# Two convolution layers on eight cores: side sums moved ahead of the taps, ScalarE's product moved ahead of the transposed copy, the last turns reordered

## The chip, the cores and the metric

One Trainium2 chip, all 8 cores, each with its own program and four of the 32 images. The metric is the device time of the slowest core in microseconds. TensorE is PE, VectorE is DVE, ScalarE is ACT, GpSimd is POOL, and SP is the queue that issues every DMA.

## What is computed

Two residual layers on x of shape (32, 64, 128, 128), both behind a group norm over pairs of channels:

```python
# layer 0: 3x3 convolution of signs with signs
x = x + conv3x3(sign(gn(x)), sign(w0))
# layer 1
h = einsum('oc,bchw->bohw', w_in, gn(x))                 # 64 -> 256 channels
h = irfft2(rfft2(h in 8x8 patches) * fft_params)         # real gains per channel and frequency
h = depthwise conv3x3(h, w_dw)
x1, x2 = split(h, 2, axis=1)
x = x + einsum('oc,bchw->bohw', w_out, gelu(x1) * x2)
```

## The kernel before, in words

A core's four images (B = 4) are cut into 16 strips of eight rows, 64 strips in all (N). Channels and row parities fill the 128 partitions. One loop runs over turns t = 0 to 67, written once for each engine, and software-pipelined by hand. In turn t:

- PE turns strip t+1 into pixel-major form (`turn`, L645), takes it to the 8x8 spectrum (`spectrum`, L651), mixes strip t with w_in in two halves q (`mix`, L664), and takes strip t-1 back to pixels in four pieces (`pixels(t-1, q, c)`, L673, half q, channel half c). `start_taps` (L682) does the first tap columns of the depthwise convolution of strip t-3 for channel half 0 (two of three columns; all three from strip 60, TAIL, on). `project` (L707) applies w_out to strip t-4, and `conv` (L631 to L637) is layer 0 for strip t+19, until turn 44.
- DVE adds the other taps in ten operations of 128x1024 (L851), ordered by the string "BBBBBABABA": B is channel half 1 in `sums[1]`, A is half 0 in `sums[0]`. The last B goes into `second`, the last A into `gate`. Between them stand the moments of layer 0's result (L802, until turn 45), their aggregation (L808) and the small statistics of `spread_part` (L812 to L816).
- ACT evacuates: `seed` (L511) writes the first B tap of strip t-3 into `sums[1]` once DVE has emptied it, then come `gelu` (L526), `copy_mixed` (L478), `keep_pixels` (L489), `keep_turned` (L459), `keep_spectrum` (L469, L471), `keep_projection` (L538), `multiply` (the product of the last B tap, L516), `keep_conv` (L455), a strip pair's sum (`stat_part`, L421) or sign (`sign_part`, L449).
- POOL does `join` (product + second, L376), `gate_part` (L382), `frame` (the gains, L369, twice), `residual` (L386) and `conv_part` (L390).
- SP copies rows of `plane` to `band` for PE's taps, stores results and loads x.

Order on each engine is the order of the code. Two PSUM banks set much of it. `side` is one bank shared by seven kinds of use: M (mean of the signs), S0 and S1 (own mean and own variance of a batch, L611), T (turn), D (spectrum), P (project) and C (conv). They take it in one order, numbered by `bank_uses`: PE waits in `side_bank(use)` until the use before has been read (`side_free`). `fresh` is one bank for the pieces of `pixels`: each waits for ACT's L489 of the piece before (`kept`).

M comes up in turns 11 and 27. S0 and S1 both come up in turns 14, 30 and 46: S0's matmul stands on PE behind the spectrum, DVE reads it, S1's matmul stands at the end of the turn, ACT reads it (L435), and POOL makes the scale from it (L357 to L362) ahead of the next turn's spectrum. Once per batch DVE aggregates at the head of that turn.

At the start eight strip pairs are summed on ACT, PE averages them with the matrix `average` (part of `sq`, loaded whole with one DMA ahead of w0), PE makes the gains (L725) as soon as the last small weight has landed, and then 16 convolutions run back to back through four banks (`first_conv`). DVE adds each to x (L857) and takes moments.

At the end, turns 60 to 67, the spectrum and mix drop out. The turn of PE at t = 64 is pixels(63, 0, 0), start_taps(61), pixels(63, 0, 1), pixels(63, 1, 0), project(60), pixels(63, 1, 1). From strip 61 on `start_taps` waits for `gelu` of the strip before (L523), which reads `sums[0]` itself.

## Time and profile before

| what | value |
|---|---|
| time, median of 3 runs | 987.66 us (986.98 to 1039.88) |
| the profiled execution's own time | 987.73 us |
| its span, slowest core (5) | 985.9 us |
| spans of the eight cores | 981.0 to 985.9 us |
| PE busy | 919.1 us (93%) |
| DVE busy | 842.7 us (85%) |
| POOL busy | 723.3 us (73%) |
| ACT busy | 695.4 us (71%) |

The span runs from the first to the last instruction of a core; 1.8 us of the time lie around it. A turn is counted here from its first L664 matmul on PE to the next turn's. All times in rows are microseconds from the span's start on core 5.

### The profile page before, as it was taken

Reading aid. Unit: us, or ns where it says so; the run is one execution under the profiler, and the core shown is the slowest. Engines: PE = TensorE matmul, PEld = TensorE weight load, DVE = VectorE, ACT = ScalarE, POOL = GpSimd, SP = SyncE. Lnnn points to the kernel's source line nnn. Section 1 sums busy time; section 2 is a strip of 40 time slices with the busy share of each in tenths; the row PEclk is TensorE's granted clock in tenths of the full one; section 3 lists DMA queues with packets and bytes.
Section 4 is the critical chain, followed back from the end, with each engine's and each line's share of the span. In section 5 each row is a group of like instructions: output and inputs, shape, how many; then the busy total and the mean of one; then the engine's idle time right before and its main releaser. Section 6 shows DMA issues by size and latency. Waiting matters only on the chain.

```text
span 985.9 us, 18673 instructions; the slowest of 8 cores (981.0 to 985.9 us)
## 1 busy us (share of the span) xinstructions
PE 919.1 (93%) x6814; PEld 530.0 (54%) x6814; DVE 842.7 (85%) x753; ACT 695.4 (71%) x1018; POOL 723.3 (73%) x379
## 2 busy tenths in 40 slices
PE   0889999999999999999999999999999999999975
PEld 0246555555556555655555565556555555566521
DVE  0563999989889998998889999999999999999866
ACT  3735877877687778777767777777677777777632
POOL 0002688878888898888789888988788888888752
PEclk9999999999999999999999999999999999999977
DMA  9908667877677888576667665575566666665651
GB/s 195 220 3 187 139 154 171 187 163 164 154 165 163 175 188 176 129 166 147 138 140 172 150 148 133 124 159 134 118 144 153 152 141 148 140 151 133 141 136 33
DMA packets 123550, 146.24 MB, mean 148 GB/s; under 512 B 16500, under 2 KB 98628, under 8 KB 123460
## 3 DMA queue, kind: packets, MB, share of 16 engines
q1 hardware_dynamic: 123460, 145.04, 66.2%
q8 instruction: 56, 0.92, 0.4%
q14 instruction: 34, 0.28, 0.1%
HBM read 25.96 MB, written 16.78 MB: 43 GB/s over the span
## 4 chain that ended last, share of the span: by engine, by line
POOL 64%; issue 21%; PE 9%; SPq 2%; DVE 1%; ACT 1%; DMA 1%; POOLq 0%; ACTq 0%; DVEq 0%
POOL filtered L369 22%; POOL second L376 14%; POOL gate L382 14%; POOL X L386 8%; POOL X L390 6%; PE sums L682 2%; PE fresh L673 2%; SPq L304 2%; PE sums L635 1%; PE sums L631 1%; PE mixed_h L664 1%; DVE sums L851 1%; DMA w_band_sb<-in_w_band 1%; PE side L651 0%; PE side L707 0%
## 5 line engine op out<-in xcount | busy, mean ns | idle before, releaser
L851 DVE SCALAR_TENSOR_TENSOR sums<-plane,w_dw_sb,sums 128x1024 f32<-128x1024 f32 (+1 forms) x510 | 632.0, 1273 | 85.1 <-ACT sums L511 76.7
L673 PEld LDWEIGHTS fresh<-sq,filtered 128*128 128x128 f32 x2048 | 247.8, 191 | 99.8 <-issue 93.8
L673 PE MATMUL fresh<-sq,filtered 128*128 128x128 f32 x2048 | 294.6, 287 | 4.6 <-ACT plane L489 3.8
L369 POOL TENSOR_TENSOR filtered<-copied_h,gains 128x1024 f32<-128x1024 f32 x122 | 289.7, 2374 | 4.2 <-PE fresh L673 2.5
L682 PE MATMUL sums<-band,diagonals 96*32 96x512 f32 x2064 | 241.0, 609 | 11.8 <-DVE gate L851 5.6
L489 ACT COPY plane<-fresh 128x512 f32<-128x512 f32 x256 | 151.1, 590 | 61.1 <-PE fresh L673 51.8
L386 POOL TENSOR_TENSOR X<-projected,X 128x512 f32<-128x512 f32 x63 | 81.0, 1286 | 147.2 <-ACT projected L538 147.2
L382 POOL TENSOR_TENSOR gate<-second,gate 128x1024 f32<-128x1024 f32 x63 | 148.8, 2361 | 10.0 <-ACT gate L526 0.8
L376 POOL TENSOR_TENSOR second<-product,second 128x1024 f32<-128x1024 f32 x63 | 150.6, 2391 | 0.9 <-ACT product L516 0.9
L664 PE MATMUL mixed_h<-w_in_sb,spectra 64*128 64x256 f32 x1024 | 145.2, 402 | 1.0 <-DVE filtered L826 1.0
L478 ACT COPY copied_h<-mixed_h 128x1024 f32<-128x1024 f32 x122 | 122.8, 1006 | 32.8 <-PE mixed_h L664 32.8
L682 PEld LDWEIGHTS sums<-band,diagonals 96*32 96x32 f32 x2064 | 61.6, 111 | 143.3 <-issue 122.7
L664 PEld LDWEIGHTS mixed_h<-w_in_sb,spectra 64*128 64x128 f32 x1024 | 88.2, 186 | 38.4 <-issue 29.5
L459 ACT COPY turned<-side 128x512 f32<-128x512 f32 x64 | 37.5, 586 | 88.8 <-PE side L645 88.8
L851 DVE SCALAR_TENSOR_TENSOR second<-plane,w_dw_sb,sums 128x1024 f32<-128x1024 f32 (+1 forms) x65 | 81.7, 1259 | 0.1
L390 POOL TENSOR_TENSOR X<-from_side,X 128x512 f32<-128x512 f32 x45 | 58.3, 1295 | 30.5 <-ACT from_side L455 30.5
L851 DVE SCALAR_TENSOR_TENSOR gate<-plane,w_dw_sb,sums 128x1024 f32<-128x1024 f32 x60 | 76.5, 1275 | 0.0
L516 ACT ACTIVATE product<-plane,w_dw_sb 128x1024 f32<-128x1024 f32 x64 | 73.7, 1152 | 0.0
L707 PE MATMUL side<-gate,w_out_sb 128*64 128x512 f32 x252 | 68.8, 624 | 3.6 <-POOL gate L382 1.7
L511 ACT ACTIVATE sums<-plane,w_dw_sb 128x1024 f32<-128x1024 f32 x64 | 71.5, 1117 | 0.6 <-DVE second L851 0.2
L538 ACT COPY projected<-side 128x512 f32<-128x512 f32 x63 | 36.9, 586 | 46.6 <-PE side L707 46.6
L651 PE MATMUL side<-sq,turned 128*128 128x128 f32 x512 | 67.8, 275 | 0.2 <-ACT stat L435 0.2
(82 smaller groups left out, 709.7 us busy)
## 6 DMA issues: line engine op xcount, KB each, us to landing
band<-plane SPq DMA_DIRECT2D x768, 130.0 KB, 2.5
X<-in_x SPq DMA_DIRECT2D x64, 256.0 KB, 5.8
result<-X SPq DMA_DIRECT2D x126, 128.0 KB, 2.5
stat_x<-in_x SPq DMA_DIRECT2D x32, 256.0 KB, 6.7
filtered<-in_w SPq DMA_DIRECT2D x1, 288.0 KB, 7.2
sq<-in_square SPq DMA_DIRECT2D x1, 256.0 KB, 7.0
result<-X SPq DMA_DIRECT2D x4, 64.0 KB, 2.1
w_in_sb<-in_w_in SPq DMA_DIRECT2D x1, 128.0 KB
```

The costliest lines, as they stand in the source:

```text
L369: nc.gpsimd.tensor_tensor(filtered[:, u % UNITS, :, :], copied_h[:, u % 2, :, :], gains[:, :].unsqueeze(1).broadcast_to([128, 4, 2 * HID]) ...
L376: nc.gpsimd.tensor_tensor(second[:, :, :], product[:, :, :], second[:, :, :], ALU.add).then_inc(joined, 1)
L382: nc.gpsimd.tensor_tensor(g, flat(second[:, :, :]), g, ALU.mult).then_inc(gated, 1)
L386: nc.gpsimd.tensor_tensor(flat(strip_x(n)), projected[:, :], flat(strip_x(n)), ALU.add).then_inc(result_done, 1)
L390: nc.gpsimd.tensor_tensor(flat(strip_x(m)), from_side[:, :], flat(strip_x(m)), ALU.add).then_inc(x1_done, 1)
L478: nc.scalar.copy(copied_h[:, u % 2].rearrange("p a b -> p (a b)"), mixed_h[:, :, :, :].rearrange("p a b c -> p (a b c)")).then_inc(copied, 1)
L489: nc.scalar.copy(plane[:, c, top:top + 4, 1:W + 1], fresh[:, :, :]).then_inc(kept, 1)
L516: nc.scalar.activation(product[:, :, :], window(n, 1, ADDED_TAP, 0, PS), ACT.Copy, scale=w_dw_sb[:, 1, ADDED_TAP:ADDED_TAP + 1]).then_inc( ...
L664: last = nc.tensor.matmul(mixed_h[:, p, i, :], spectra[64 * p:64 * p + 64, n % 2, 2 * q + i, :], w_in_sb[64 * p:64 * p + 64, :], start=Tru ...
L673: last = nc.tensor.matmul(fresh[:, r, :], filtered[:, u % UNITS, 2 * (r % 2) + r // 2, HID * c:HID * c + HID], to_pixels, start=True, stop ...
L682: last = nc.tensor.matmul(rows[QUAD * g:QUAD * g + QUAD], diagonals[0:3 * QUAD, 4 * dx + g, :], band[0:3 * QUAD, n % BAND_RING, g, 4 * q:4 ...
L851: nc.vector.scalar_tensor_tensor(out=goes, in0=window(n, c, tap, row, rows), scalar=w_dw_sb[:, c, tap:tap + 1], in1=there, op0=ALU.mult, o ...
```

## The change

Five things change; no operation of the loop is added or taken away.

1. Side sums. M, S0 and S1 move on PE from behind the spectrum (S1: from the end of the turn) to the place just ahead of `start_taps`, and ahead of T in the order of the bank. S0 and S1 are split over two turns: DVE aggregates in turn 13 (29, 45) behind the moments, S0 is in turn 14 (30, 46) and S1 in turn 15 (31, 47). DVE's small statistics stand behind the moments instead of behind the sixth tap; ACT's readings of M and S1 stand ahead of `keep_turned`; POOL's three small operations stand behind `join`.
2. ACT's `multiply(t - 3)` moves from behind the last `keep_pixels` to ahead of `keep_turned`, so its wait for `joined` is now for POOL's L376 of the same turn.
3. Tail. At t = 64 `start_taps(61)` moves behind pixels(63, 1, 1).
4. Waits that another wait already implies are dropped on PE: `signed` in conv, `x1_ready` in turn, `side_free` for the second half and `copied` for the first half of mix, `framed` for the second pixels of a half, `band_in` for the second half of the taps.
5. Start. `average` is loaded alone and first; `ident` and the two transform matrices come last. ACT averages before it takes the signs of w0, and PE's gains matmul and DVE's diagonals and gains move behind the fourth convolution.

```diff
-WEIGHT_LOADS = 6
+WEIGHT_LOADS = 8
@@ side_work, bank_uses
-    if (t + 2) % STRIPS == 0 and t + 2 < N:
-        out["spread"] = (t + 2) // STRIPS
+    for name, ahead in (("together", 3), ("spread_mean", 2), ("spread", 1)):
+        if (t + ahead) % STRIPS == 0 and t + ahead < N:
+            out[name] = (t + ahead) // STRIPS
...
-        for name, there in (("T", "step" in work), ("D", "step" in work), ("M", "mean" in work),
-                            ("S0", "spread" in work), ("P", t >= 4), ("C", "conv" in work),
-                            ("S1", "spread" in work)):
+        for name, there in (("M", "mean" in work), ("S0", "spread_mean" in work), ("S1", "spread" in work),
+                            ("T", "step" in work), ("D", "step" in work), ("P", t >= 4), ("C", "conv" in work)):
@@ sync
-            sp.dma_start(sq[:, :, :], square).then_inc(first_weights, 16)
-            sp.dma_start(w0_sb, w0).then_inc(first_weights, 16)
+            sp.dma_start(average, square[:, 1, :]).then_inc(average_in, 16)
+            sp.dma_start(w0_sb, w0).then_inc(conv_weights, 16)
...
+                             (ident, square[:, 0, :]), (sq[:, 2:4, :], square[:, 2:4, :])):
@@ gpsimd, turn
                     join(t - 4)
+                if "spread" in work:
+                    spread_part(work["spread"], USES[t, "S1"])
@@ scalar, start
-            act.wait_ge(first_weights, 16 * 2)
+            mean_part(0)
+            act.wait_ge(conv_weights, 16)
             nc.scalar.activation(w_conv[:, :], w0_sb, ACT.Sign).then_inc(conv_signs, 1)
-            mean_part(0)
@@ scalar, turn
                     keep_pixels(t - 1, 0, 0)
+                if "mean" in work:
+                    mean_part(work["mean"])
+                if "spread" in work:
+                    variance_part(USES[t, "S1"])
+                if real(t - 3):
+                    multiply(t - 3)
                 if "step" in work:
                     keep_turned(USES[t, "T"])
...
-                if real(t - 3):
-                    multiply(t - 3)
@@ tensor
-                pe.wait_ge(signed, min(m // 2 + 1 + m % 2, STRIPS // 2 * (m // STRIPS + 1)))
+                if m < FIRST_CONVS + 2:
+
+                    pe.wait_ge(signed, min(m // 2 + 1 + m % 2, STRIPS // 2 * (m // STRIPS + 1)))
...
-                pe.wait_ge(side_free, USES[n - STEP_LEAD, "D"])
+                if q == 0:
+
+                    pe.wait_ge(side_free, USES[n - STEP_LEAD, "D"])
                 if u - 1 < 2 * FIRST_FRAMES:
                     pe.wait_ge(framed, u)
-                else:
+                elif q:
                     pe.wait_ge(copied, u - 2 * FIRST_FRAMES)
...
-                pe.wait_ge(framed, u + 1)
+                if c == 0:
+                    pe.wait_ge(framed, u + 1)
@@ tensor, turn
                     pixels(t - 1, 0, 0)
-                if real(t - 3) and t - 3 < LAST:
+                if "mean" in work:
+                    sums_mean(work["mean"], USES[t, "M"])
+                if "spread_mean" in work:
+                    own_mean(work["spread_mean"], USES[t, "S0"])
+                if "spread" in work:
+                    own_var(work["spread"], USES[t, "S1"])
+                if real(t - 3) and t - 3 < LAST and t != N:
                     start_taps(t - 3)
...
+                if t == N:
+                    start_taps(t - 3)
                 if "conv" in work:
@@ vector, turn
-                if "spread" in work:
-                    aggregate(work["spread"])
                 add_taps(t - 3, 0, 2)
                 if "moments" in work:
                     conv_moments(work["moments"])
-                add_taps(t - 3, 2, 6)
-                if "spread" in work:
-                    spread_part(work["spread"], USES[t, "S0"])
-                add_taps(t - 3, 6, 14)
+                if "spread_mean" in work:
+                    spread_part(work["spread_mean"], USES[t, "S0"])
+                if "together" in work:
+                    aggregate(work["together"])
+                add_taps(t - 3, 2, 14)
```

The order of instructions shows the moves at three places. On ACT, a plain turn (7) before, from the pixels copy of the first piece to the next turn's seed (L511); brackets name the semaphores it waits for:

```order
L489 COPY plane<-fresh 128x4x128 [waits tapped,fresh_full]
L459 COPY turned<-side 128x512 [waits side_full]
L478 COPY copied_h<-mixed_h 128x1024 [waits framed,mixed]
L489 COPY plane<-fresh 128x4x128 [waits tapped,fresh_full]
L469 ACTIVATE spectra<-side,shift,rstd 128x8 [waits mixed,rstd_done,side_full]
L471 ACTIVATE spectra<-side,rstd 128x8x63
L489 COPY plane<-fresh 128x4x128 [waits tapped,fresh_full]
L538 COPY projected<-side 128x512 [waits result_done,side_full]
L489 COPY plane<-fresh 128x4x128 [waits tapped,fresh_full]
L516 ACTIVATE product<-plane,w_dw_sb 128x1024 [waits joined]
L455 COPY from_side<-side 128x512 [waits x1_done,side_full]
L449 ACTIVATE signs<-X,neg_mean 128x8x128 [waits first_full,centred]
```

And the same stretch of the changed kernel, whose lines are numbered four higher here (the seed is L515):

```order
L493 COPY plane<-fresh 128x4x128 [waits tapped,fresh_full]
L520 ACTIVATE product<-plane,w_dw_sb 128x1024 [waits joined]
L463 COPY turned<-side 128x512 [waits side_full]
L482 COPY copied_h<-mixed_h 128x1024 [waits framed,mixed]
L493 COPY plane<-fresh 128x4x128 [waits tapped,fresh_full]
L473 ACTIVATE spectra<-side,shift,rstd 128x8 [waits mixed,rstd_done,side_full]
L475 ACTIVATE spectra<-side,rstd 128x8x63
L493 COPY plane<-fresh 128x4x128 [waits tapped,fresh_full]
L542 COPY projected<-side 128x512 [waits result_done,side_full]
L493 COPY plane<-fresh 128x4x128 [waits tapped,fresh_full]
L459 COPY from_side<-side 128x512 [waits x1_done,side_full]
L453 ACTIVATE signs<-X,neg_mean 128x8x128 [waits first_full,centred]
```

The product stood ninth behind the copy and close ahead of the next seed; now it is the first thing behind the copy.

On PE, turn 14 before, around the matmul of S0 (L611):

```order
L651 MATMUL side<-sq,turned 128x128 [waits side_free]
L651 MATMUL side<-sq,turned 128x128 x3
L611 MATMUL side<-mean_var,sq 128x1 [waits side_free,own_moments]
L673 MATMUL fresh<-sq,filtered 128x128 [waits kept,framed]
L673 MATMUL fresh<-sq,filtered 128x128 x3
```

Turn 14 now, around the same matmul (L615), with the taps (L694), the transposes (L653) and the mix (L674) behind it:

```order
L684 MATMUL fresh<-sq,filtered 128x128 [waits kept,framed]
L684 MATMUL fresh<-sq,filtered 128x128 x3
L615 MATMUL side<-mean_var,sq 128x1 [waits side_free,own_moments]
L694 MATMUL sums<-band,diagonals 32x512 [waits band_in1,tapped]
L694 MATMUL sums<-band,diagonals 32x512 x15
L653 MATMUL side<-sq,X 128x128 [waits first_x1,side_free]
L653 MATMUL side<-sq,X 128x128 x3
L674 MATMUL mixed_h<-w_in_sb,spectra 128x256 [waits copied]
```

The sum has changed places from between two users of its bank that follow at once to between two with the taps among them.

On PE, turns 64 and 65 now, from pixels(63, 0, 1) on (L719 is a projection); before, the first L694 pair stood ahead of all of it:

```order
L684 MATMUL fresh<-sq,filtered 128x128 [waits kept]
L684 MATMUL fresh<-sq,filtered 128x128 x3
L684 MATMUL fresh<-sq,filtered 128x128 [waits kept,framed]
L684 MATMUL fresh<-sq,filtered 128x128 x3
L719 MATMUL side<-gate,w_out_sb 64x512 [waits gated,side_free]
L719 MATMUL side<-gate,w_out_sb 64x512
L684 MATMUL fresh<-sq,filtered 128x128 [waits kept]
L684 MATMUL fresh<-sq,filtered 128x128 x3
L694 MATMUL sums<-band,diagonals 32x512 [waits band_in1,gelu_done]
L694 MATMUL sums<-band,diagonals 32x512 x23
L694 MATMUL sums<-band,diagonals 32x512 [waits band_in0,gelu_done]
L694 MATMUL sums<-band,diagonals 32x512 x23
```

The taps of strips 61 and 62 now follow each other with nothing between.

## Rows read from the trace of the kernel before

**Rows 1.** Stages: turns 45 to 47, 48 to 62, 63 to the end (length, busy time of each engine)

```profile
687.06:726.74 39.68, 38.10 (x295) 23.52 (x293) 36.69 (x34) 27.73 (x42) 32.63 (x19) 1.00 0.58 134
726.74:921.46 194.72, 188.98 (x1441) 115.32 (x1441) 186.47 (x152) 142.89 (x203) 159.94 (x76) 1.00 0.63 145
921.46:985.90 64.44, 45.79 (x297) 17.56 (x296) 41.79 (x43) 23.68 (x31) 31.83 (x16) 0.79 0.43 98
```

**Rows 2.** Timeline of PE, turn 7 (start, duration, what)

```profile
154.25 1.16 PE L673 MATMUL fresh<-sq,filtered 128*128 128x128 f32 x8
155.24 1.06 PE L651 MATMUL side<-sq,turned 128*128 128x128 f32 x8
...
158.33 1.16 PE L673 MATMUL fresh<-sq,filtered 128*128 128x128 f32 x8
159.32 0.81 PE L631 MATMUL side<-signs,w_conv 128*128 128x512 bf16 x3
```

**Rows 3.** Turns 7, 11 and 14: length, busy PE, PEld, DVE, ACT, POOL

```profile
146.87:160.84 13.97, 13.96 (x108) 8.16 (x106) 12.85 (x12) 10.83 (x17) 11.93 (x7) 1.00 0.84 191
...
202.85:218.19 15.34, 14.23 (x110) 8.38 (x108) 14.23 (x13) 11.30 (x20) 11.91 (x7) 1.00 0.84 185
246.20:262.80 16.60, 14.62 (x111) 8.68 (x109) 15.88 (x17) 12.04 (x18) 13.15 (x7) 1.00 0.66 146
```

**Rows 4.** Timeline of PE, turn 11: the sum M

```profile
213.39 0.36 PE L611 MATMUL side<-x_sums,sq 128*128 128x8 f32 x2 [1.11 <-ACT spectra L471]
```

**Rows 5.** Timeline of DVE, turn 14: aggregation, moments, the operation that frees the bank

```profile
248.26 0.58 DVE L808 BATCH_NORM_AGGREGATE mean_var<-moments 128x2 f32<-128x96 f32 x1
...
251.61 0.69 DVE L802 BATCH_NORM_STATS2 moments<-X 128x6 f32<-128x512 f32 x1
...
257.31 0.15 DVE L814 TENSOR_TENSOR stat<-side,mean_var 128x1 f32<-128x1 f32 x1
```

**Rows 6.** Timelines of POOL and ACT, turn 7: the join, and the transposed copy behind ACT's idle time

```profile
149.99 2.38 POOL L376 TENSOR_TENSOR second<-product,second 128x1024 f32<-128x1024 f32 x1
...
153.29 0.59 ACT L459 COPY turned<-side 128x512 f32<-128x512 f32 x1 [1.20 <-PE side L645]
```

**Rows 7.** Timelines of DVE, ACT and PE, turns 53 and 54

```profile
794.80 10.16 DVE L851 SCALAR_TENSOR_TENSOR sums<-plane,w_dw_sb,sums 128x1024 f32<-128x1024 f32 x8 [0.92 <-ACT sums L511]
...
807.41 10.16 DVE L851 SCALAR_TENSOR_TENSOR sums<-plane,w_dw_sb,sums 128x1024 f32<-128x1024 f32 x8
...
805.00 1.15 ACT L516 ACTIVATE product<-plane,w_dw_sb 128x1024 f32<-128x1024 f32 x1
806.26 1.12 ACT L511 ACTIVATE sums<-plane,w_dw_sb 128x1024 f32<-128x1024 f32 x1
...
807.39 3.64 PE L682 MATMUL sums<-band,diagonals 96*32 96x512 f32 x32 [0.76 <-DVE gate L851]
```

**Rows 8.** Timelines of PE, ACT and POOL, turns 63 to 66

```profile
923.69 5.36 PE L682 MATMUL sums<-band,diagonals 96*32 96x512 f32 x48
...
938.87 8.71 PE L682 MATMUL sums<-band,diagonals 96*32 96x512 f32 x48 [1.78 <-ACT gate L523]
...
956.33 8.51 PE L682 MATMUL sums<-band,diagonals 96*32 96x512 f32 x48 [3.67 <-ACT gate L523]
...
967.43 1.11 ACT L511 ACTIVATE sums<-plane,w_dw_sb 128x1024 f32<-128x1024 f32 x1
...
938.35 2.35 POOL L376 TENSOR_TENSOR second<-product,second 128x1024 f32<-128x1024 f32 x1
```

**Rows 9.** Timelines of ACT and PE, start

```profile
25.36 0.19 ACT L421 ACTIVATION_READ_ACCUMULATOR X<-X 128x1 f32 x1
...
27.12 3.23 ACT L449 ACTIVATE signs<-X,neg_mean 128x1024 bf16<-128x1024 f32 x3
...
28.08 1.22 PE L725 MATMUL side<-filtered 40*128 40x256 f32 x2 [1.59 <-DMA w_band_sb<-in_w_band]
29.23 1.46 PE L631 MATMUL sums<-signs,w_conv 128*128 128x512 bf16 x3
```

More of the change, by code:

```diff
@@ L396, in _ @@
                     join(t - 4)
+                if "spread" in work:
+                    spread_part(work["spread"], USES[t, "S1"])
+                if real(t - 4) and t - 4 < LAST:
                     gate_part(t - 4)
@@ L405, in _ @@
                     conv_part(work["conv"], t)
-                if "spread" in work:
-                    spread_part(work["spread"], USES[t, "S1"])
         @block.scalar
@@ L580, in _ @@
                     keep_spectrum(work["step"], USES[t, "D"])
-                if "mean" in work:
-                    mean_part(work["mean"])
                 if real(t - 1):
@@ L642, in turn @@
                 side_bank(use)
-                x1_ready(pe, n)
+                if n < CONV_LEAD + 2:
+                    x1_ready(pe, n)
                 for r in range(PAIRS):
@@ L719, in last_project @@
                 last.then_inc(last_projected, 1)
-            pe.wait_ge(first_weights, 16 * 2)
+            pe.wait_ge(average_in, 16)
             sums_mean(0, USES[-1, "M0"])
-            pe.wait_ge(weights_in, 16 * WEIGHT_LOADS)
-            side_bank(USES[-1, "G"])
-            nc.tensor.matmul(side[:, 0:2 * HID], pick_sb, fft_sb, start=True, stop=True).then_inc(side_full, 1)
             pe.wait_ge(conv_signs, 1)
@@ L733, in _ @@
                 first_conv(m)
+                if m == 3:
+                    pe.wait_ge(weights_in, 16 * WEIGHT_LOADS)
+                    side_bank(USES[-1, "G"])
+                    nc.tensor.matmul(side[:, 0:2 * HID], pick_sb, fft_sb, start=True, stop=True).then_inc(side_full, 1)
             sums_mean(1, USES[-1, "M1"])
@@ L759, in _ @@
                     spectrum(USES[t, "D"])
-                if "mean" in work:
-                    sums_mean(work["mean"], USES[t, "M"])
-                if "spread" in work:
-                    own_mean(work["spread"], USES[t, "S0"])
                 if real(t - 1):
@@ L772, in _ @@
                     conv(side[:, :], work["conv"]).then_inc(side_full, 1)
-                if "spread" in work:
-                    own_var(work["spread"], USES[t, "S1"])
                 if t - 2 == LAST:
@@ L785, in _ @@
             nc.vector.memset(plane[:, :, :, W + 1:W + 2], 0.0).then_inc(vector_cleared, 1)
-            dve.wait_ge(first_weights, 16 * 2)
-            dve.wait_ge(weights_in, 16 * WEIGHT_LOADS)
-            for dy in range(3):
-                last = nc.vector.tensor_copy(blocks[QUAD * dy:QUAD * dy + QUAD, :],
-                                             ident[QUAD * dy:QUAD * dy + QUAD, QUAD * dy:QUAD * dy + QUAD])
-            last.then_inc(vector_cleared, 1)
-            dve.wait_ge(vector_cleared, 3)
-            nc.vector.tensor_tensor(diagonals[0:3 * QUAD], blocks[0:3 * QUAD].unsqueeze(1).broadcast_to([3 * QUAD, 12, QUAD]),
-                                    w_band_sb[0:3 * QUAD].unsqueeze(2).broadcast_to([3 * QUAD, 12, QUAD]),
-                                    ALU.mult).then_inc(diagonals_done, 1)
-            dve.wait_ge(side_full, USES[-1, "G"])
-            nc.vector.tensor_copy(gains[:, :], side[:, 0:2 * HID]).then_inc(side_free, 1)
             def conv_moments(m):
@@ L857, in first_add, with keep_weights @@
                 nc.vector.tensor_tensor(flat(strip_x(m)), first_bank[m % 4], flat(strip_x(m)), ALU.add).then_inc(first_x1, 1)
+            def keep_weights():
+                dve.wait_ge(weights_in, 16 * WEIGHT_LOADS)
+                for dy in range(3):
+                    last = nc.vector.tensor_copy(blocks[QUAD * dy:QUAD * dy + QUAD, :],
+                                                 ident[QUAD * dy:QUAD * dy + QUAD, QUAD * dy:QUAD * dy + QUAD])
+                last.then_inc(vector_cleared, 1)
+                dve.wait_ge(vector_cleared, 3)
+                nc.vector.tensor_tensor(diagonals[0:3 * QUAD], blocks[0:3 * QUAD].unsqueeze(1).broadcast_to([3 * QUAD, 12, QUAD]),
+                                        w_band_sb[0:3 * QUAD].unsqueeze(2).broadcast_to([3 * QUAD, 12, QUAD]),
+                                        ALU.mult).then_inc(diagonals_done, 1)
+                dve.wait_ge(side_full, USES[-1, "G"])
+                nc.vector.tensor_copy(gains[:, :], side[:, 0:2 * HID]).then_inc(side_free, 1)
             first_add(0)
@@ L862, in _ @@
                 conv_moments(m - 1)
+                if m == 4:
+                    keep_weights()
             conv_moments(STRIPS - 1)
@@ L875, in _ @@
                     frame(t, 1)
-                if "spread" in work:
-                    aggregate(work["spread"])
                 add_taps(t - 3, 0, 2)
@@ L880, in _ @@
                     conv_moments(work["moments"])
-                add_taps(t - 3, 2, 6)
-                if "spread" in work:
-                    spread_part(work["spread"], USES[t, "S0"])
-                add_taps(t - 3, 6, 14)
+                if "spread_mean" in work:
[3 more added lines that the diff above has]
+                add_taps(t - 3, 2, 14)
             for q in range(2):
```

9 lines of the change are left out of this document (5 added, 4 removed).

## The prediction

> **What bounds the kernel now.** I read the stages first, then PE's timeline turn by turn, then who waits at the places where a turn is longer than its neighbours. A plain turn is PE's: turn 7 lasts 13.97 us and PE is busy for 13.96 [rows 3]. So there only what leaves a hole in PE costs time. Turns 11 and 14 are longer, 15.34 and 16.60, and PE's busy time grows by far less [rows 3]: in turn 11 the side sum waits 1.11 us for ACT's second spectrum copy, because both want the one `side` bank back to back [rows 4].
>
> From turn 48 on layer 0's convolution is gone and PE's work shrinks to 188.98 of 194.72 us; DVE is busy for 186.47 [rows 1]. Here the bound changes hands. Turns 53 and 54 show it: PE's taps in turn 54 wait 0.76 us for DVE's last operation into `gate`, and DVE before that sat 0.92 us waiting for ACT's seed (L511) [rows 7]. The seed was late because ACT had the product (L516) to do first. In turn 54 itself the product ends at 806.15, just as DVE has emptied `sums[1]`, and the seed starts at 806.26: so from the first B tap of one turn to that of the next DVE takes 807.41 - 794.80 = 12.61 us [rows 7]. Fifteen turns took 12.98 on average [rows 1].
>
> The last 64.44 us have PE busy for 45.79 only [rows 1]. They are a chain: taps of 61, gelu, taps of 62, projection, seed of 63, then DVE. The two sets of taps, 48 matmuls each, take 8.71 and 8.51 us where the same 48 took 5.36 just before [rows 8].
>
> **The change, part by part.** I sum against the profiled execution, 987.73 us (span 985.9 and 1.8 around it), which stands at the median of the runs, 987.66.
>
> *Side sums, turns 11 and 27.* The sum moves to where the bank has long been free, so the hole goes and its two matmul passes stay. They take 0.36 us up to the drain of the last [rows 4]; in a running stream I take 0.25. 15.34 becomes 13.97 + 0.25 = 14.22: -1.1 each, -2.2.
>
> *Side sums, turns 14 and 15, 30 and 31.* Before, 16.60 + 13.97 = 30.57 [rows 3], so 2.63 us lost. Now each of the two turns gets 0.25. But the new place has a wait of its own. ACT's copy of T starts 153.29 - 146.87 = 6.42 us into turn 7, as soon as PE's transposes (some 0.65) are done [rows 6], so behind the taps PE wants the bank at about 5.75, and with the sum ahead of the taps at 6.0; DVE frees it only with L814, which stands behind the moments. Those start 251.61 - 246.20 = 5.41 into the turn and give way to the next after 0.60, and L814 ends some 0.25 later: 6.26, with the semaphore 6.3 [rows 5]. Wait: 0.3. The aggregation (0.58) moves to turn 13 and may hold the gate operation, and so the taps of turn 14, by 0.1 [rows 5]. Turn 14 is then 13.97 + 0.25 + 0.3 + 0.1 = 14.62 and turn 15 14.22, together 28.84: -1.7 each pair, -3.4. ACT's reading of M and S1 and POOL's small ones lie beside the taps.
>
> *Turns 45 to 47.* The same sums meet turns that DVE almost bounds. Of 39.68 us [rows 1] I expect 38.7: three turns at PE's 12.6, the 0.25 twice, and 0.4 for what of DVE's aggregation and statistics (some 0.9 in all) doesn't fit beside PE. -1.0.
>
> *The product ahead of the transposed copy.* In a plain turn ACT idles 1.20 us before L459 and POOL's join ends at 152.37, when that idle time begins to run [rows 6]. The product (1.15, rows 7) fits: copy done at about 154.1 instead of 153.88 (152.37 + 0.05 + 1.05 to the next operation's start + 0.6), and PE's spectrum wants it at 155.24 [rows 2]. PE bounds these turns, so the gain is nothing but a few late tap starts, -0.2. In turns 48 to 62 the seed no longer stands behind the product. Then nothing but the loop DVE's last B, seed, DVE's first B is left, and that is the 12.61 of rows 7; PE alone would need 188.98/15 = 12.6 as well. 194.72 - 15 x 12.61 = 5.6: -5.6. Bounds: 4 if the seed is still late in some turns, 6.1 if the loop closes faster.
>
> *Tail.* PE no longer puts the taps of 61 ahead of three pieces of pixels. But ACT's product of 61 now stands ahead of the copy of pixels(63, 0, 1) and waits for POOL's join of 60, which ends at 940.70 [rows 8]. Product 1.15, copy 0.6, then two more rounds of piece and copy: the taps of 61 start at about 945.5 instead of 938.87. With 8.7 us for them, 1.1 for the gelu, and the taps of 62 right behind at the full pace of 5.36, these end at 960.7. The seed of 63 came 967.43 - 964.84 = 2.6 us after their end, 1.05 of it the product, which is gone from there; now at 962.2 instead of 967.43. DVE and what follows it run from that seed to the end as before. -5.2. Bounds: both sets slow, -2.0; both at full pace, -8.5 (the same sum with 8.71 + 8.51, and with twice 5.36).
>
> The granted clock is what parts these: it averages 0.79 in the last stage against 1.00 before [rows 1], that is, the lower level of 1.2 GHz for part of it. The Trainium skill (TensorE: Matmul & The Clock Gate, "What's actually happening") says that the slow state is the default and activity releases it; by that rule this edit speaks against itself, as the pieces with their waits now stand ahead of the taps. The trace agrees in that slow taps follow the holes of 1.78 and 3.67 us [rows 8].
>
> *Waits dropped.* Seven a turn. The boundary ahead of L631 carries two waits, that ahead of L651 one, both behind eight equal matmuls: 159.32 - 158.33 = 0.99 and 155.24 - 154.25 = 0.99 [rows 2]. So a wait that is fulfilled costs PE 0.00, at most 0.01 by the rounding: 0, bound -0.01 x 7 x 60 = -4. The skill (Perfetto Trace Analysis, "Identifying Dependency Chains") says that an instruction with several waits may have event-semaphore instructions put in front; by that rule the drop takes instructions from PE's queue, but this stream absorbs them.
>
> *Start.* PE's first convolution started at 29.23 behind the gains matmul of 1.22, and the first sign would have let it start at about 28.3 [rows 9]. Now ACT waits for the mean (the last sum is there at 25.55) and takes the signs of w0 behind it, so the first sign is ready at about 28.5. PE gains 0.6, gives back some 0.3 for the gains matmul in between, and DVE's 1.6 us of small work is absorbed over later convolutions by four banks. -0.3; bounds -0.7 and +0.5 (if PE's clock rises later than before).
>
> Sum: -2.2 - 3.4 - 1.0 - 0.2 - 5.6 - 5.2 - 0 - 0.3 = -17.9. 987.7 - 17.9 = 969.8 us.
>
> **Rivals.**
>
> *Both tap sets slow (0.17).* For: both were slow, and PE has more holes before them now. Against: the second set now follows 8.7 us of taps with nothing but one gelu between. Time: 969.8 + 3.2 = 973.0.
>
> *Both at full pace (0.14).* For: the 48 matmuls before them ran so. 969.8 - 3.3 = 966.5.
>
> *The late stage keeps its pace (0.13).* The seed leaves the product's shadow but meets another: DVE's loop is longer than 12.61 in every second turn for a reason of its own. Against: DVE's 0.92 us before the tap is put down to the seed alone. 969.8 + 5.6 = 975.4.
>
> *Waits are worth their upper bound (0.04).* 965.6.
>
> *Slower than before (0.03).* ACT is in order: the product waits for POOL's join, and behind it now stand L459, PE's spectrum and the turn. Margin: join ends at 152.37, L459 would end at 154.1, wanted at 155.24; it decides once the join comes over 1.1 us later. If it came 1.5 us later in every turn, 0.4 x 60 = 24 us: 994. Against: the join starts right behind POOL's other work, which hangs on PE's own rhythm.
>
> **How the numbers follow.** My forecast has 0.46, the rivals 0.17, 0.14, 0.13, 0.04 and 0.03, and 0.03 is for what I don't see. The range takes in the forecast with the bounds of start and late stage and three of the rivals: 965.5 to 975.5. Two per cent, about what a measurement of this kernel can tell from no change, is 967.9. Below it lie the full-pace rival nearly whole, the waits, and a tenth of the forecast's case: 0.25. Slower by over 2%: only the last rival, 0.02. Within: 0.73.
>
> **What would show it.** Turn 11 at 14.2 and turns 14 + 15 at 28.8 with a short wait of the transposes for DVE; no hole behind the spectrum. Turns 48 to 62 at 12.6 each. A plain turn still 13.96: if shorter, the waits cost something. Taps of 61 starting 24 us into turn 63, and their lengths with the granted clock. The first convolution at 28.6. Wrong would be plain turns above 14.0 with ACT's L520 waiting for POOL and PE's spectrum for the copy.

## The result, and the profile after

The changed kernel takes 972.60 us (median of 4 runs, 972.12 to 972.95), the kernel before 987.57 beside it on the same chip. The ratio is 0.985, 95% interval 0.984 to 0.987: 15.0 us faster, where 17.9 were forecast. The total lies inside the range, but two of the terms behind it do not hold, as the profile and the experiments show. Executions in which the cores of one die run at a lower granted clock than the others are left out of all numbers; of the run `probe` there are no others, and its times are those of the undisturbed die.

The profiled execution took 972.40 us, span 970.6. Its stages, in the columns of [rows 1]: turns 0 to 2, 45 to 47, 48 to 62, and 63 to the end.

```profile
63.34:90.53 27.19, 23.90 (x177) 17.20 (x175) 10.39 (x11) 14.17 (x26) 2.59 (x2) 1.00 0.59 124
682.03:720.67 38.64, 37.97 (x294) 23.52 (x292) 37.10 (x35) 28.73 (x41) 32.62 (x19) 1.00 0.61 137
720.67:910.17 189.50, 188.82 (x1441) 115.53 (x1440) 186.25 (x151) 144.76 (x203) 159.78 (x76) 1.00 0.66 149
910.17:970.62 60.45, 42.19 (x297) 17.73 (x296) 42.24 (x43) 23.13 (x30) 31.83 (x16) 0.87 0.46 105
```

Turns 45 to 47 went from 39.68 to 38.64, turns 48 to 62 from 194.72 to 189.50, the last stage from 64.44 to 60.45. PE is busy for nearly all of the third stage now, as DVE is.

Turns 7, 11, 14 and 15, the same columns, against [rows 3]:

```profile
146.65:160.62 13.97, 13.96 (x108) 8.15 (x106) 12.90 (x12) 10.92 (x16) 11.89 (x7) 1.00 0.84 184
202.59:216.68 14.09, 14.07 (x109) 8.37 (x107) 13.02 (x12) 11.29 (x19) 11.90 (x7) 1.00 0.83 180
245.06:259.47 14.41, 14.20 (x109) 8.37 (x107) 13.78 (x14) 11.04 (x15) 11.88 (x7) 1.00 0.66 148
259.47:274.71 15.24, 14.13 (x109) 8.38 (x107) 15.06 (x14) 11.17 (x17) 12.74 (x10) 1.00 0.84 184
```

Turn 7 is as before, turn 11 has lost its hole. Turn 15 is the surprise: 15.24 for 14.13 us of PE work. Timelines of PE, DVE and POOL there:

```profile
251.23 0.66 PE L653 MATMUL side<-sq,X 128*128 128x128 f32 x4 [0.17 <-DVE stat L816]
...
262.90 3.64 PE L694 MATMUL sums<-band,diagonals 96*32 96x512 f32 x32 [1.09 <-DVE gate L853]
...
251.03 0.15 DVE L816 TENSOR_TENSOR stat<-side,mean_var 128x1 f32<-128x1 f32 x1
251.21 1.84 DVE L818 SCALAR_TENSOR_TENSOR stat<-stat,mean_var 128x1 f32<-128x1 f32 x1
...
250.67 2.36 POOL L385 TENSOR_TENSOR gate<-second,gate 128x1024 f32<-128x1024 f32 x1
```

The third small operation of the statistics, one element per partition, takes 1.84 us. It ends at 253.05, and POOL's gate operation at 253.03. DVE is late by this for the rest of the turn, and the taps of turn 15 wait 1.09 us for its `gate`. The operation just ahead of it, under the same POOL operation, took 0.15; it reads PSUM.

The last turns, PE, SP, ACT and DVE:

```profile
931.15 2.04 PE L684 MATMUL fresh<-sq,filtered 128*128 128x128 f32 x8 [3.04 <-ACT plane L493]
933.12 1.77 PE L719 MATMUL side<-gate,w_out_sb 128*64 128x512 f32 x4
...
935.91 5.36 PE L694 MATMUL sums<-band,diagonals 96*32 96x512 f32 x48
942.41 5.36 PE L694 MATMUL sums<-band,diagonals 96*32 96x512 f32 x48 [1.14 <-ACT gate L527]
947.70 1.08 PE L719 MATMUL side<-gate,w_out_sb 128*64 128x512 f32 x4
953.32 7.88 PE L694 MATMUL mixed_h<-band,diagonals 96*32 96x512 f32 x48 [4.54 <-DMA band<-plane]
...
929.02 18.42 SPq L287 DMA_DIRECT2D band<-plane  x12
947.48 1.34 SPq L330 DMA_DIRECT2D result<-X  x2
948.93 2.48 SPq L287 DMA_DIRECT2D band<-plane  x4
...
949.31 1.12 ACT L515 ACTIVATE sums<-plane,w_dw_sb 128x1024 f32<-128x1024 f32 x1
...
963.44 1.89 DVE L911 TENSOR_TENSOR gate<-second,gate 128x512 f32<-128x512 f32 x2 [2.47 <-ACT gate L536]
```

The wait of 3.04 us for ACT, which stands behind the product and POOL's join, was expected; that the piece behind it takes 2.04 us instead of 1.16 and the projection 1.77 instead of 1.08 was not. The taps of 61 start 25.7 us into turn 63. Both tap sets of [rows 8] run at full pace now, and the seed of 63 comes at 39.1 us into turn 63 instead of 46.0. But the last taps wait 4.54 us for the band rows of strip 63, run slowly (7.88), and DVE waits 2.47 us for their gelu. From that seed to the end it takes 21.3 us, where it took 18.5.

### The profile page after: what moved, and what is told of

Same layout as the page of the kernel before. It is cut to its first block, busy times and chain, and to the rows that moved or that the text cites. A ratio compares the mean times of both kernels' runs of the same rounds, so it can differ in the third digit from the quotient of the medians.

```text
span 970.6 us, 18335 instructions; the slowest of 8 cores (968.0 to 970.6 us)
## 1 busy us (share of the span) xinstructions
PE 914.1 (94%) x6814; PEld 530.1 (55%) x6814; DVE 846.3 (87%) x753; ACT 704.1 (73%) x1018; POOL 722.7 (74%) x379
## 4 chain that ended last, share of the span: by engine, by line
PE 38%; POOL 34%; issue 13%; SPq 5%; DVE 4%; ACT 3%; DMA 2%; POOLq 0%; ACTq 0%; DVEq 0%
POOL filtered L372 14%; PE fresh L684 10%; PE sums L694 9%; POOL gate L385 8%; POOL second L379 8%; PE mixed_h L674 5%; PE side L719 3%; DVE sums L853 2%; SPq L287 2%; POOL X L389 2%; PE side L659 2%; PE side L641 2%; POOL X L393 2%; PE side L637 2%; SPq L306 2%
## 5 line engine op out<-in xcount | busy, mean ns | idle before, releaser
L694 PE MATMUL sums<-band,diagonals 96*32 96x512 f32 x2064 | 234.5, 595 | 4.7 <-DVE gate L853 2.6
L674 PE MATMUL mixed_h<-w_in_sb,spectra 64*128 64x256 f32 x1024 | 145.2, 402 | 0.9 <-DVE filtered L828 0.9
L694 PEld LDWEIGHTS sums<-band,diagonals 96*32 96x32 f32 x2064 | 61.0, 109 | 130.0 <-issue 117.5
L674 PEld LDWEIGHTS mixed_h<-w_in_sb,spectra 64*128 64x128 f32 x1024 | 88.1, 186 | 39.3 <-issue 30.0
L520 ACT ACTIVATE product<-plane,w_dw_sb 128x1024 f32<-128x1024 f32 x64 | 73.7, 1151 | 44.9 <-POOL second L379 44.9
L515 ACT ACTIVATE sums<-plane,w_dw_sb 128x1024 f32<-128x1024 f32 x64 | 71.3, 1114 | 8.3 <-DVE second L853 7.8
L719 PE MATMUL side<-gate,w_out_sb 128*64 128x512 f32 x252 | 68.7, 623 | 1.9
L530 ACT ACTIVATE gate<-gate 128x1024 f32<-128x1024 f32 x60 | 63.0, 1051 | 0.0
```

The lines of the kernel that those rows point to most:

```text
L674: last = nc.tensor.matmul(mixed_h[:, p, i, :], spectra[64 * p:64 * p + 64, n % 2, 2 * q + i, :], w_in_sb[64 * p:64 * p + 64, :], start=Tru ...
L694: last = nc.tensor.matmul(rows[QUAD * g:QUAD * g + QUAD], diagonals[0:3 * QUAD, 4 * dx + g, :], band[0:3 * QUAD, n % BAND_RING, g, 4 * q:4 ...
L719: last = nc.tensor.matmul(side[64 * p:64 * p + 64, :], w_out_sb[:, :], rows[:, :, p, :], start=True, stop=True)
```

## The experiments

Turn lengths are differences between the starts of PE's first matmuls into `mixed_h` in each run's own timelines; "the tail" is from turn 63's start to the end of the span. Where one number stands for a run, it is the median of its eight cores. Each ratio is to runs of the kernel before on the same chip. Profile lines show one core; where the others differ, the text says so.

| run | total | ratio (95%) | turns 3-44 | 45-47 | 48-62 | tail (cores) |
|---|---|---|---|---|---|---|
| before | | | 596.1 | 39.68 | 194.7 | 60.6-64.5 |
| changed | 972.60 | 0.985 (0.984-0.987) | 590.8 | 38.64 | 189.3 | 60.2-61.2 |
| product_back | 984.03 | 0.996 (0.994-0.997) | 591.1 | 41.90 | 194.2 | 60.8-64.0 |
| taps_back | 968.85 | 0.981 (0.979-0.983) | 590.7 | 38.64 | 189.3 | 56.3-58.0 |
| waits_back | 973.10 | 0.985 (0.983-0.987) | 591.4 | 38.64 | 189.3 | 58.9-60.3 |
| sums_back | 978.32 | 0.990 (0.988-0.992) | 594.8 | 39.61 | 189.1 | 59.8-62.5 |
| spread_psum | 972.38 | 0.985 (0.984-0.987) | 589.3 | 38.65 | 189.3 | 60.0-61.7 |
| third_slot | 969.15 | 0.982 (0.980-0.984) | 590.7 | 38.64 | 189.3 | 57.6-58.2 |
| seeds | 966.49 | 0.979 (0.977-0.981) | 590.7 | 38.64 | 189.3 | 53.8-55.5 |
| product_only | 976.28 | 0.988 (0.986-0.989) | 596.4 | 39.62 | 189.1 | 56.5-58.2 |
| best | 965.99 | 0.978 (0.976-0.979) | 589.6 | 38.65 | 189.4 | 54.3-55.4 |

### The parts undone one by one

The product (`product_back`), in ACT's order:

```diff
                     keep_pixels(t - 1, 0, 0)
-                if real(t - 3):
-                    multiply(t - 3)
...
                     keep_pixels(t - 1, 1, 1)
+                if real(t - 3):
+                    multiply(t - 3)
```

> Against the changed kernel, ACT's product goes back behind the last piece of pixels; all else stays. If the late stage is shorter because the seed left the product's shadow: turns 48 to 62 go back from 12.62 to about 12.98 us each (15 turns, +5.4), the tail gets longer by about 1 us (the product stands ahead of two seeds again), plain turns stay at 13.96; ratio to before about 0.991 (979 us). Rival (the late stage gained from the dropped waits or the side sums instead): turns 48 to 62 stay at 12.62, ratio stays 0.985.

Measured: turns 48 to 62 at 12.95, as expected; the total is 11.4 us longer, not 6.5. Turns 45 to 47 took 41.0 to 44.4 us by core. Core 1's timelines show why:

```profile
700.15 2.23 DVE L818 SCALAR_TENSOR_TENSOR stat<-stat,mean_var 128x1 f32<-128x1 f32 x1
...
712.24 6.96 PE L694 MATMUL sums<-band,diagonals 96*32 96x512 f32 x32 [2.16 <-DVE gate L853]
```

With the product late, DVE's third small operation meets POOL in turn 46 too and takes 2.23 us. DVE sets the pace there, so PE has a hole of 2.16 us, and on this core the 32 taps behind it take 6.96 instead of 3.64. On cores 0, 2, 3 and 6 they take 3.64 behind the same hole, and the three turns 41.0. In the changed kernel that operation takes 0.22 in turn 46: POOL is idle. The tail is only 0.8 us longer (median 61.5 against 60.7).

The taps of 61 (`taps_back`), in PE's order:

```diff
-                if real(t - 3) and t - 3 < LAST and t != N:
+                if real(t - 3) and t - 3 < LAST:
                     start_taps(t - 3)
...
-                if t == N:
-                    start_taps(t - 3)
```

> Against the changed kernel, the taps of 61 go back ahead of the turn's pixels; all else stays. If the order in the tail is worth the 4 us that the tail lost: from turn 63's start to the end 64.5 us on core 2 instead of 60.4, ratio about 0.989. Rival (the tail gains from the product's move, and the order of the taps gives nothing since last_taps then waits for its band rows anyway): the tail stays within 1 us of 60.4, since taps of 61 that start earlier also free the band slot earlier, and last_taps waits less.

Neither: the kernel got faster, 968.85 us. Beside the moved product, the taps' new place costs about 4 us. The slowest core's PE, where turn 63 starts at 910.36:

```profile
926.65 5.36 PE L694 MATMUL sums<-band,diagonals 96*32 96x512 f32 x48 [0.74 <-ACT gate L527]
...
939.73 8.56 PE L694 MATMUL sums<-band,diagonals 96*32 96x512 f32 x48 [2.64 <-ACT gate L527]
948.22 1.08 PE L719 MATMUL side<-gate,w_out_sb 128*64 128x512 f32 x4
949.23 5.36 PE L694 MATMUL mixed_h<-band,diagonals 96*32 96x512 f32 x48
```

The first set starts 9.4 us earlier in the turn and is at full pace already; the second is slow here, while cores 0 to 3 run it at 5.36 behind the same 2.64 us. The last taps follow with no hole, or with one of 0.4 to 1.5 us where the second set was fast, since the band slot of 61 came free long before. The seed of 63 comes at 39.5 us, practically where the changed kernel has it.

The two moves do not add up in the tail. By medians it is 62.4 us with neither, 61.5 with the taps moved alone (`product_back`), 56.5 with the product alone (`taps_back`) and 60.7 with both.

The waits (`waits_back`): every wait that was dropped on PE stands again, for instance

```diff
-                if c == 0:
-                    pe.wait_ge(framed, u + 1)
+                pe.wait_ge(framed, u + 1)
```

> Against the changed kernel, every wait that was dropped on PE stands again (some seven a turn); all else stays. If a fulfilled wait costs PE nothing: plain turns 13.96, turns 48 to 62 12.62, ratio 0.985. Rival (0.01 us each): plain turns 14.03, about +4 us in all, ratio 0.989.

Measured: 13.96 and 12.62, the same total. On every core turns 0 to 2 are longer, 27.41 against 27.19 (27.40 before). There PE waits for ACT's copies, and a turn takes 0.06 to 0.09 us longer when another, fulfilled wait stands with the late one. On some cores turn 3, 8 or 24 is longer as well, by up to 3.5 us, and the tail is 0.9 us shorter by the median, since the last taps wait 3.3 to 3.4 us for their band rows instead of 4.0 to 4.5. Whether the waits have a part in these is open.

The side sums (`sums_back`: sums, aggregation, and what ACT and POOL do with them, in their old places)

> Against the changed kernel, the side sums, the aggregation and what reads them go back to their old places; all else stays. If the gains by stages add up: turns 11 and 27 at 15.34 (+1.25 each), turns 14 + 15 and 30 + 31 at 30.57 (+0.9 each), turns 45 to 47 at 39.7 (+1.0), together about +5.3 us, ratio about 0.990. DVE's third small operation of the statistics should be back at 0.2 us, since POOL has nothing to do where it then stands. Rival (1.84 us come from the operation itself in this program): it stays at 1.8.

Measured: 15.34 in turns 11 and 27, 30.42 in 14 + 15, 45 to 47 at 39.61, as expected, together +5.0; the total is +5.7. DVE's third small operation is back at 0.22 us on every core.

The start (`start_back`: loads, first mean, gains matmul and DVE's diagonals in their old places)

> The changed kernel with loads, first mean, gains matmul and DVE's diagonals in their old places. If the start's edit gives 0.3 us: turn 0 begins 0.1 to 0.5 us later (mean over the cores 63.0 instead of 62.7). Rival (it gives nothing, since the start waits for something else): the mean stays within 0.1, less than the cores differ among themselves.

Measured, as means over the cores: the first convolution starts at 28.70 instead of 27.72, and from there to turn 0 it takes 34.14 instead of 35.01. Turn 0 begins at 62.83 against 62.73. The edit moves PE's start by 1.0 us and gives 0.9 back; among themselves the cores differ by 1.8 in the changed kernel and by 2.9 here.

### DVE's small operation under POOL

The first test adds one operation a turn (`probe`) that nothing reads:

```diff
+                if 4 <= t < N and t % 2 == 0:
+                    nc.vector.tensor_tensor(scratch[:, t:t + 1], w_dw_sb[:, 0, 0:1], w_dw_sb[:, 1, 0:1], ALU.mult)
+                if 4 <= t < N and t % 2:
+                    nc.vector.tensor_scalar(scratch[:, t:t + 1], w_dw_sb[:, 0, 0:1], 2.0, None, ALU.mult)
```

> The changed kernel with one more small DVE operation in each turn from 4 to 63, behind the moments; it writes a scratch column that nothing reads. In even turns it multiplies two SBUF columns (128x1 each), in odd turns it doubles one SBUF column. Theory (a DVE operation with two SBUF operands waits until POOL's running operation ends; one with a single SBUF operand does not): in even turns 0.15 to 0.2 us where POOL is idle, and up to 2.4 us, ending together with POOL's operation, where POOL is at work (in plain turns that is so); in odd turns always 0.15 or so. Rival (the long one was a late semaphore or slow start of that single operation): both kinds stay at 0.15 to 0.25 in every turn. A second rival (POOL slows every small DVE operation on SBUF): both kinds are long.

The groups of the two lines on core 4 (shortest, median and longest in ns), and two neighbouring turns:

```profile
L898 DVE TENSOR_TENSOR scratch<-w_dw_sb x30: 144/2070/2115, 108.6 to 952.5; 128x1 f32<-128x1 f32 x30
L900 DVE TENSOR_SCALAR scratch<-w_dw_sb x30: 135/138/151, 123.3 to 965.9; 128x1 f32<-128x1 f32 x30
```

```profile
151.62 2.37 POOL L386 TENSOR_TENSOR gate<-second,gate 128x1024 f32<-128x1024 f32 x1
153.10 0.14 DVE L900 TENSOR_SCALAR scratch<-w_dw_sb 128x1 f32<-128x1 f32 x1
...
169.09 2.36 POOL L386 TENSOR_TENSOR gate<-second,gate 128x1024 f32<-128x1024 f32 x1
169.38 2.09 DVE L898 TENSOR_TENSOR scratch<-w_dw_sb 128x1 f32<-128x1 f32 x1
```

Both kinds meet POOL at work; only the one with two SBUF operands waits, and it ends with POOL's operation (169.38 + 2.09 = 171.47, 169.09 + 2.36 = 171.45). Of the 30, 29 end within 0.03 us of one of POOL's, on each of the eight cores; the one of 0.14 doesn't. Both rivals fall. On cores 4 to 7 the span is 1021 to 1023 us, some 53 more than the changed kernel's, and the thirty operations take 48 us. In turns 3 to 44 they take 40 us and the stage is 40 to 45 longer, with a granted clock of 0.98 to 0.99 instead of 1.00; in turns 48 to 62, 8 us of them cost 5. So most of the wait reaches the end.

The second test changes what the third operation reads (`spread_psum`; PE adds the variance by a second matmul of one column). Of its two tensor operands one now lies in PSUM; the scalar column still comes from SBUF:

```diff
-                nc.vector.scalar_tensor_tensor(out=own_spread, in0=off_mean, scalar=off_mean,
-                                               in1=mean_var[:, 1:2], op0=ALU.mult, op1=ALU.add)
+                nc.vector.scalar_tensor_tensor(out=own_spread, in0=side[:, 0:1], scalar=mean_var[:, 0:1],
+                                               in1=off_mean, op0=ALU.subtract, op1=ALU.mult)
```

> Against the changed kernel only the statistics' third small operation differs: it multiplies the difference by (side - mean) read from PSUM again, so that it has one SBUF operand and one in PSUM, and PE adds the variance with a second one-column matmul. Theory (two SBUF operands wait for POOL): the operation takes 0.15 to 0.2 us instead of 1.84, the taps of turn 15 no longer wait 1.09 us for DVE, turn 15 is 14.2 to 14.4 instead of 15.24, turns 14 + 15 about 28.8, and the same for 30 + 31; together -1.8 us. Rival (its semaphore wait is what takes long): 1.84 stays and turns 14 + 15 stay at 29.66.

POOL and DVE, turn 14 of its slowest core:

```profile
250.80 2.36 POOL L386 TENSOR_TENSOR gate<-second,gate 128x1024 f32<-128x1024 f32 x1
...
251.32 0.22 DVE L820 SCALAR_TENSOR_TENSOR stat<-side,mean_var,stat 128x1 f32<-128x1 f32 x1
```

Under the same POOL operation it takes 0.22. Turns 14 + 15 are 28.97 on every core (14.66 + 14.30), as are 30 + 31: -1.4 us, not -1.8, because the bank is now freed by this operation and the transposes wait longer. The total doesn't show it; turns 3 to 44 do (589.3 against 590.8), and on this profile's slowest core the tail was 61.6 us against 60.4.

The third puts the product in its old place and keeps this operation (`product_back_psum`, both edits above):

> The changed kernel with the product in its old place (which cost 2.4 to 5.7 us in turns 45 to 47, beside what it cost in turns 48 to 62) and the statistics' third small operation with one operand in PSUM. If that loss is DVE's wait of 2.2 us for POOL in turn 46 (where DVE sets the pace), handed on to PE: turns 45 to 47 take 38.6 to 39.5 us instead of 41.0 to 44.4, turns 48 to 62 stay at 194.2. Rival (the late seed alone does it): turns 45 to 47 stay at 41 or more.

Turns 45 to 47 took 39.05 us on every core, turns 48 to 62 194.5. So all but 0.4 of the 2.4 to 5.7 us in 45 to 47 came from this wait, with the slow taps behind it.

The Trainium skill (SBUF — State Buffer, "Who interferes with whom") says that a DVE instruction with two SBUF inputs contends with a GpSimd instruction that reads SBUF, and that the port pair which the two share is an exclusive lock. The traces agree: 1.84 us with both tensor operands in SBUF, ending with POOL's operation, and 0.22 with one in PSUM.

### The tail

Only the product is moved, in the kernel before (`product_only`):

> The kernel before with nothing changed but the place of ACT's product (ahead of the copy of the transposed columns). If the tail gained from the product alone and the moved taps cost what the run with the taps in their old place showed: turns 48 to 62 at 12.62 each (-5.4), the tail at 56.3 to 58 us instead of 60.6 to 64.5 (-6), plain turns unchanged, total about -11.5 us, ratio 0.988. Rival (the gains need the side sums' and taps' new places as well): turns 48 to 62 gain, the tail stays above 60, ratio 0.993 to 0.995.

The first theory holds: 976.28 us, -11.8 of the change's 15.0. PE on its slowest core, where turn 63 starts at 916.74, against [rows 8]:

```profile
933.04 5.36 PE L682 MATMUL sums<-band,diagonals 96*32 96x512 f32 x48 [0.74 <-ACT gate L523]
...
946.12 8.61 PE L682 MATMUL sums<-band,diagonals 96*32 96x512 f32 x48 [2.64 <-ACT gate L523]
```

The gelus of 60 and 61 and the seed of 63 no longer stand behind a product. The hole ahead of the taps of 61 is 0.74 instead of 1.78 us and the set takes 5.36 instead of 8.71; the hole ahead of the next is 2.64 instead of 3.67. The seed of 63 comes 39.5 us into turn 63 instead of 46.0. That is three times some 1.05 us, and 3.35 for the pace of the taps of 61.

The pace differs by core. These are the taps of 61 in the kernel before, on cores 2 and 0:

```profile
937.75 5.36 PE L682 MATMUL sums<-band,diagonals 96*32 96x512 f32 x48 [1.77 <-ACT gate L523]
...
938.68 7.05 PE L682 MATMUL sums<-band,diagonals 96*32 96x512 f32 x48 [1.77 <-ACT gate L523]
```

Behind the same hole they took 5.36 on two cores, 7.05 on three and 8.4 to 8.7 on three; in `product_only` they took 5.36 on all eight.

The band rows of 63 go to free room (`third_slot`: five slots of X that are stored by then), so that SP doesn't wait for `started` of 61:

```diff
+                if n == LAST:
+                    for k in range(5):
+                        sp.wait_ge(stored[k], 128)
-                if n >= BAND_RING:
+                elif n >= BAND_RING:
                     sp.wait_ge(started, n - BAND_RING + 1)
```

> Against the changed kernel the band rows of strip 63 go into free room in X instead of the slot that strip 61 used, so SP no longer waits for the taps of 61. Theory (in the tail last_taps waits for these rows because the moved taps of 61 free the slot late): last_taps follows the projection of 61 with no hole, near 948.8 instead of 953.3, DVE no longer waits 2.47 us for the last gelu, the tail is 58.0 to 58.5 on core 2 instead of 60.4. Rival (the rows are late because of the pixels of 63 themselves or of SP's 12 issues): the hole shrinks by less than 1 us and the end stays.

PE and DVE on its slowest core:

```profile
946.94 1.08 PE L728 MATMUL side<-gate,w_out_sb 128*64 128x512 f32 x4
947.95 5.36 PE L703 MATMUL mixed_h<-X,diagonals 96*32 96x512 f32 x48
...
960.14 1.28 DVE L920 TENSOR_TENSOR gate<-second,gate 128x512 f32<-128x512 f32 x2
```

The hole of 4.54 us is gone, the last taps are at full pace, DVE doesn't wait; the tail is 57.6 to 58.2. That is a little better than expected, and the 4 us that the taps' new place costs are mostly this.

The seeds (`seeds`: taps of 61 in the old place, and in ACT's order)

```diff
-                if real(t - 3):
+                if real(t - 3) and t < N:
                     seed(t - 3)
...
                     keep_pixels(t - 1, 0, 1)
+                if t == N:
+                    seed(t - 2)
...
                     keep_pixels(t - 1, 1, 0)
+                if t in (N - 1, N + 1):
+                    seed(t - 2)
```

> Taps of 61 in their old place, ahead of the pixels, and ACT's seeds of 61, 62 and 63 moved ahead of pieces of its own queue (of 61 ahead of the projection of 59, of 62 behind the piece 63,0,1, of 63 ahead of the projection of 61). If the tail is DVE's chain of B taps with the holes of 3.99, 3.85 and 2.98 us in front of each first tap, which the taps' old place shows: the three holes become about 2, 1.2 and 1.1 us, the tail is about 51 us instead of 56.3, total near 964 us, ratio about 0.976. Rival (PE's chain of taps, gelu and projection bounds it): the tail stays above 55.

DVE on its slowest core:

```profile
922.08 7.92 DVE L855 SCALAR_TENSOR_TENSOR sums<-plane,w_dw_sb,sums 128x1024 f32<-128x1024 f32 x6 [1.83 <-ACT sums L515]
931.21 1.28 DVE L855 SCALAR_TENSOR_TENSOR second<-plane,w_dw_sb,sums 128x1024 f32<-128x1024 f32 x1 [1.22 <-POOL gate L385]
933.76 7.92 DVE L855 SCALAR_TENSOR_TENSOR sums<-plane,w_dw_sb,sums 128x1024 f32<-128x1024 f32 x6 [1.27 <-ACT sums L515]
...
944.26 8.00 DVE L855 SCALAR_TENSOR_TENSOR sums<-plane,w_dw_sb,sums 128x512 f32<-128x512 f32 x12 [1.27 <-ACT sums L515]
953.74 1.41 DVE L855 SCALAR_TENSOR_TENSOR second<-plane,w_dw_sb,sums 128x512 f32<-128x512 f32 x2 [1.48 <-POOL gate L385]
```

The three holes are near what was expected: in `taps_back` they were 3.99, 3.85 and 2.98, so they gave 6.5 us. But 2.7 went to two new ones (1.22, 1.48), where DVE waits until POOL has read `second`, and about 1 us to a wait for the last gelu. The tail lost 2 us, not 5; it is 53.8 on the one core that ran the taps of 62 at 5.36, and 55.4 to 55.5 on the four that took over 8.5, so PE's chain, the rival, has a part in it.

All together (`best`), with POOL's residual of 61 behind its join of 62 and the gelu of 61 ahead of the last piece of pixels:

> The changed kernel with the taps of 61 in their old place, the seeds of 61 to 63 moved ahead, the third small operation reading PSUM, and further: gelu of 61 ahead of the last piece of pixels, POOL's residual of 61 behind its join of 62. Theory: 14 + 15 and 30 + 31 at 28.97 (-1.4 in all), and in the tail POOL's gate of 62 comes 2 to 3 us earlier, so that DVE's last B taps no longer wait 1.48 us, and the taps of 62 start with a hole of 0.3 instead of 1.6 us and at full pace; tail 52 to 53.5 us against 54 to 55.5. Total 962.5 to 964.5, ratio 0.975 to 0.977. Rival (PE's taps of 62 stay slow, and the tail stays at 54 to 55.5): 965, ratio 0.978.

965.99 us, ratio 0.978: faster than both kernels, though not measurably better than `seeds` (0.979). Turns 3 to 44 gained the 1.2 us of the operand in PSUM. In the tail the expectation missed; it stayed at 54.3 to 55.4. PE on its slowest core:

```profile
936.41 5.36 PE L704 MATMUL sums<-band,diagonals 96*32 96x512 f32 x48 [0.25 <-ACT gate L530]
941.78 1.08 PE L729 MATMUL side<-gate,w_out_sb 128*64 128x512 f32 x4
946.47 8.41 PE L704 MATMUL mixed_h<-band,diagonals 96*32 96x512 f32 x48 [3.61 <-DMA band<-plane]
```

The hole ahead of the taps of 62 is 0.25 and they run at full pace, as was meant. So PE is done with them early, waits 3.61 us for the band rows of 63, and runs the last taps slowly. The band rows together with the other room for them were not tried.

## Why the prediction was right or wrong

*Plain turns, turns 48 to 62, turns 45 to 47.* Right, with their sizes: 13.96; -5.2 to -5.5 for -5.6, and `product_back` gives them back; 38.64 for 38.7. That the product fits behind the join held: ACT does wait for POOL there (L520, 44.9 us in all), and PE's spectrum doesn't.

*Side sums, turns 11 and 27.* 14.09 for 14.22: a sum in a running stream costs 0.13, not 0.25.

*Turns 14 and 15, 30 and 31.* The step that failed is a cost left out. Of the three small operations I followed the one that frees the bank; the third I counted at nothing. It had stood where POOL was idle, and now stands under POOL's gate operation. Turn 14 was better than forecast (14.41 for 14.62), turn 15 worse (15.24 for 14.22). With the operation's operand in PSUM it is 14.66 and 14.30, the forecast within 0.13 in all. Where POOL would be could be read: [rows 6] has its join at 3.12 us into the turn, and the gate operation stands right behind it. That it would hold DVE up no row shows, as the operation took 0.22 in each turn before.

*Tail.* The size, -5.2 against -4.0, is near by luck. Four steps failed.

- The attribution: the sum credits the product with 1.05 us, ahead of the seed of 63. It was gone from ahead of the gelus of 60 and 61 as well, and the shorter hole went with the full pace. Alone it is worth some 6 in the tail (`product_only`: 56.5 to 58.2 by core, median 56.6, against 60.6 to 64.5, median 62.4).
- The pace of the taps of 61: I took 8.7 us and they took 5.36, in the old place too once the product had moved, and on two cores even before. The rival of both sets at full pace is what happened to the two sets, and its 966.5 us did not.
- The pace of what stands ahead of them: they start at 25.7 us into turn 63 instead of 24.0, and 1.6 of that is the slow piece and projection behind the hole of 3.04.
- "DVE and what follows it run from that seed to the end as before": this took 2.8 us more. SP's band rows of 63 wait until the taps of 61 are done, and these had been moved back by 9.4 us. I followed PE and ACT and left out the queue that the moved taps release.

Beside the moved product, the move of the taps makes the kernel slower by 3.7 us (972.60 against 968.85).

*Waits.* 0 as forecast where PE streams; 0.2 us in turns 0 to 2, where PE waits anyway.

*Start.* The first step is right in kind (1.0 us earlier for 0.6 forecast), the giving back larger (0.9 for 0.3): 0.1 in all, less than the cores differ.

*Sum.* From -17.9 to the -15.3 of the two profiled executions (987.73 and 972.40): +1.6 for the two pairs of turns, +1.2 for the tail and +0.4 for turns 48 to 62, against -0.3 for turns 11 and 27, -0.2 for turns 0 to 2 and -0.1 for the start on these cores.

## What to carry to other kernels

When an instruction is moved, list all that it releases, on every queue: a late tap set held back twelve DMA issues. When a small DVE operation is moved, look at where its operands lie and what POOL does at the new place. And undo each part of a change by itself, even where the total comes out as forecast: here one part of a good change cost 4 us, and only beside another part. Look at every core, too, before a duration is put down to what stands ahead of it: here the slowest core was one with slow taps.

## What the hardware showed that was not expected

- A DVE operation on 128x1 with two SBUF operands takes 0.14 to 0.22 us when POOL is idle and up to 2.2 us when POOL runs a 128x1024 operation; it ends with it. With one operand in PSUM, or a single SBUF operand, it takes 0.14 to 0.22 beside POOL.
- The 48 taps of the tail, over all eight cores of the thirteen profiles other than `probe`: behind a hole of 0.24 to 1.51 us each of 94 sets took 5.36 us. Behind 1.60 to 2.64 us, 8 sets took 5.36, 13 took 7.05 and 13 took 8.3 to 8.7. Behind 3.29 to 4.85 us none of 72 kept the pace: 7.05 to 8.72. The granted clock over such a set was 1.00 at 5.36 us, 0.76 at 7.05 and 0.61 at 8.71. So the same hole went with different paces on different cores, and what decides between them is open.
- A second, fulfilled wait costs a running PE nothing that shows in turns of 13.96 and 12.62 us; in turns 0 to 2, where PE stands waiting for the first, it costs 0.06 to 0.09 us a turn.
